# A graph layer with a routed expert layer on one Trainium2 core: the second stage written without a loop, its neighbour counts taken ahead of it

## The chip, the cores and the metric

The kernel runs on one core of one Trainium2 chip. The metric is device time in microseconds (us). A core has a matmul engine (TensorE, PE in the profile; its weight loads are PEld), a vector engine (VectorE, DVE), a scalar engine (ScalarE, ACT), GpSimd (POOL) and a queue engine for DMAs (SyncE, SP). They run side by side, each in the order of its own program, and wait for each other on semaphores. Matrix products land in eight PSUM banks, here `bankA[0..3]`, `bankT`, `bankB`, `bankC` and `bankR`.

## What is computed

```python
def _L0_gnn_ref(x, wc, wn, bias, edge_index):        # 1250 nodes, 512 channels, 41250 edges
    alpha = x @ wc
    beta = x @ wn
    sums = segment_sum(beta[dst], src);  counts = segment_sum(ones, src)
    return alpha + sums / counts[:, None] + bias

def _L0_ffn_ref(x, Wr, br, W1, b1, W2, b2):          # 8 experts, each 512 -> 512 -> 512
    probs = softmax(x @ Wr + br);  G = max(probs);  idx = argmax(probs)
    h1 = relu(x @ W1[idx] + b1[idx])
    return G[:, None] * (h1 @ W2[idx] + b2[idx])

x = x + _L0_gnn_ref(layernorm(x), wc, wn, bias, [src, dst])
x = x + _L0_ffn_ref(layernorm(x), Wr, br, W1, b1, W2, b2)
```

## The kernel before

The 1250 nodes are ten blocks of 128 (`NT` = 10). The work has three stages.

**Stage 1** (about 8 to 138 us) goes block by block. PE multiplies the normalized block with `wn` (L1163, the products `beta`) and with `wc` (L1182, `alpha`, into `bankC`), and turns the edge list into a 1280 x 1280 table of neighbour counts, `adj`, by small products of one-hot tiles (L1138, 33 tiles a block in 11 groups `g`). DVE makes the one-hot tiles (L729, L731), ACT some of them (L486). Block 0 is special: the edge list is turned on PE into `bankR` and `bankC` (L1111, L1112), and DVE's `keys(1, 3)` copies a part of it out of `bankC` (L680) before `alpha` of block 0 may overwrite that bank; PE waits for it on `keys_out` at L1180. In block 1 DVE also runs `rest_of_tables()` (L682 to L690) at group 5, whose cast of `diff` (L688) PE needs for the first `turn` (L1121) of block 1. DVE's reciprocal of the next block's deviation (L751) waits for ACT's root (L493).

**Stage 2** (about 139 to 206 us) again goes over ten blocks. `sums(i)` on PE first counts the neighbours of block i by ten one-column products (L1262), then sums their `beta` by twenty products of 512 columns (`partial`, L1201), into `bankA[0]` and `bankA[1]` in turn. Between these stand `join(i - 2)` (L1243, router logits into `bankB`) and `second_turn(i - 1)` (L1227), both behind `partial(5)`, then `router(i - 1)` (L1235) and `rank(i - 2)` (L1251, L1252). DVE's `graph_out(i)` adds the padding to the counts, takes the reciprocal (L875, L876), makes the new row block `part` (L881) and its second norm (L793 to L801); `choose` and `add_hot` (L803 to L824) pick the expert of each token. Blocks 0 to 3, 8 and 9 are written out on PE with fixed addresses; blocks 4 to 7 run in a `Fori` loop of two blocks a turn, whose addresses come from registers. DVE and ACT loop over blocks 2 to 7. When the last block is chosen, DVE turns the ranks into slots (L966 to L996). The function `warm` (L1101) issues PE work whose result isn't used.

**Stage 3** gathers the tokens of each expert by 17 indirect DMAs (L445), and for each of the 17 tiles PE turns the rows (`xs_turn`, L1355), multiplies with W1 (`up`, L1365), turns again (L1381) and multiplies with W2 (`down`, L1374). SP loads the last five slices of W2 (1 MB each, L386) when the rows of stage 2 are stored, the last of them only when the fourth gather has landed, and then `b2` (2 MB, L389), which DVE needs at L1040.

Of the kernel before, what the change touches and what calls it, by code (L numbers as in the profile page):

```python
# [37 lines left out]
EARLY = NT - 4  # L38
# [93 lines left out]
def build(nc, x, src, dst, wc, wn, bias, Wr, br, W1, b1, W2, b2, tab, out):  # L132
# [8 lines left out]
    with ctx:  # L141
# [88 lines left out]
        rcount = sb("rcount", [P, 1], f32)  # L230
        stat2 = sb("stat2", [P, 6], f32)
# [12 lines left out]
        def carve(n):  # L244
# [48 lines left out]
            b1_turned b2_loaded b2_added stairs_ready rows_kept rows_stored later_rows sent_ready at_slots  # L293
# [14 lines left out]
        w2v = w2_sb[:, :].rearrange("p (e k n) -> p e k n", e=NEXP, k=KC)  # L308

# [4 lines left out]
        def _(sp):  # L314
# [53 lines left out]
            with sp.Else():  # L368

                sp.wait_ge(s("lhs_ready"), 3)  # L370
                sp.dma_start(wide_iota, tab[:, T_COLS:]).then_inc(s("wide_loaded"), 16)
# [90 lines left out]
        def _(act):  # L462
# [132 lines left out]
            with act.If(slow == 0):  # L595
# [49 lines left out]
        def _(dve):  # L645
# [64 lines left out]
            def body(i, first=False, second=False, final=False):  # L710
# [7 lines left out]
                for g in range(NG):  # L718
# [17 lines left out]
                    if first and g == 9:  # L736
                        keys(1, 3)
# [53 lines left out]
            def second_norm(i, ch):  # L791

                ch.link(V.bn_stats(stat2[:, :], part[:, :]))  # L793
# [4 lines left out]
                ch.link(V.reciprocal(mv2[:, 1:2], std2[:, :]))  # L798
                wait_for(dve, s("xn2_turned"), i)
                V.tensor_scalar(xn[:, :], part[:, :], mv2[:, 0:1], mv2[:, 1:2], ALU.subtract, ALU.mult).then_inc(s("xn2_ready"), 1)  # L800
                V.tensor_copy(X[:, bass.ds(i, 1), H:H + 2].squeeze(1), mv2[:, :]).then_inc(s("rows_kept"), 1)  # L801

            def choose(i):  # L803

                c = Chain(dve, s("routed"), i * 5)
                of = bass.ds(i, 1)
                dve.wait_ge(s("logits_done"), i + 1)
                mine = logit[:, of, :].squeeze(1)
                c.link(V.tensor_tensor(mine, bankB[:, bass.ds(i * NEXP, NEXP)], br_b[:, :], ALU.add))
                c.link(V.tensor_reduce(top[:, of], mine, AX, ALU.max))  # L810
                at_top = eqmax[:, of, :].squeeze(1)
                c.link(V.tensor_scalar(at_top, mine, top[:, of], None, ALU.is_equal))

                c.link(V.scalar_tensor_tensor(place[:, of, :].squeeze(1), at_top, -float(NEXP - 1),
                                              not_top[:, of, :].squeeze(1), ALU.mult, ALU.add))
                c.link(V.tensor_reduce(best[:, of], place[:, of, :].squeeze(1), AX, ALU.min))
                V.tensor_scalar(hot[:, of, :].squeeze(1), iota8, best[:, of], None, ALU.is_equal).then_inc(s("chosen"), 1)

            def add_hot(i):

                dve.wait_ge(s("chosen"), i + 1)
                dve.wait_ge(s("hot_summed"), i + 1)
                V.tensor_tensor(hot_sum[:, bass.ds(i + 1, 1), :].squeeze(1), hot_sum[:, bass.ds(i, 1), :].squeeze(1),
                                hot[:, bass.ds(i, 1), :].squeeze(1), ALU.add).then_inc(s("hot_summed"), 1)  # L824
# [44 lines left out]
            with dve.If(slow == 0):  # L869
                def graph_out(i, par):  # L870

                    c = Chain(dve, s("dve_fast"), i * 4)
                    Xi = X[:, bass.ds(i, 1), 0:H].squeeze(1)
                    dve.wait_ge(s("counts_done"), i + 1)
                    c.link(V.tensor_tensor(count[:, :], bankA[2 + par][:, 0:1], padding[:, bass.ds(i, 1)], ALU.add))  # L875
                    c.link(V.reciprocal(rcount[:, :], count[:, :]))  # L876
# [4 lines left out]
                    V.scalar_tensor_tensor(part[:, :], bankA[par][:, :], rcount[:, 0:1], Xi, ALU.mult, ALU.add).then_inc(s("x1_ready"), 1)  # L881
                    dve.wait_ge(s("x1_ready"), i + 1)
                    second_norm(i, c)
                    assert c.n == 4
                graph_out(0, 0)
                graph_out(1, 1)
                with dve.Fori(1, NT // 2 - 1) as m:
                    for par in range(2):
                        choose(m * 2 + (par - 2))
                        add_hot(m * 2 + (par - 2))  # L890
                        graph_out(m * 2 + par, par)
                for i in range(NT - 2, NT):
# [3 lines left out]
                    choose(i - 2)  # L896
                    add_hot(i - 2)
                    graph_out(i, i % 2)
            with dve.Else():

                dve.wait_ge(s("lhs_ready"), 3)
# [528 lines left out]
```

## Time and profile before

| what | us |
|---|---|
| runs: median of 3 (lowest, highest) | 363.64 (362.62, 363.98) |
| the profiled execution | 363.26 |
| its span, first to last instruction | 361.5 |
| PE busy (share of the span) | 342.5 (95%) |
| DVE busy | 219.8 (61%) |
| ACT busy | 167.8 (46%) |

The span leaves out 1.76 us around the first and the last instruction. The mean granted clock of PE was 0.986 of its full speed. PE is busy in nearly every slice; what counts is where it stands idle, where its instructions come slower than they could, and who ends each wait.

### The profile page before, as it was taken

The numbers are of one execution on the slowest core, as the hardware profiler recorded it, in microseconds if no ns is written. First come the engines' busy times: TensorE is split into PE (matmuls) and PEld (weight loads), VectorE is DVE, ScalarE is ACT, GpSimd is POOL, SyncE is SP. The second block draws the span as 40 slices with busy tenths as digits, with TensorE's granted clock in tenths as the row PEclk, the third lists the DMA queues.
The fourth block names the chain that finished last, engine by engine and source line by source line (L and its number), as shares of the span: only waits on it lengthen the run. The fifth ranks groups of instructions, "written<-read, shape, count | busy, mean of one in ns | idle before, by whom it ended". The sixth has DMA issues, their size and how long they took to land.

```text
span 361.5 us, 7512 instructions
## 1 busy us (share of the span) xinstructions
PE 342.5 (95%) x1861; PEld 202.1 (56%) x1862; DVE 219.8 (61%) x852; ACT 167.8 (46%) x490; POOL 57.5 (16%) x76
## 2 busy tenths in 40 slices
PE   8699999999999999999999858999999999999983
PEld 3457576657666666777777324544544544544531
DVE  4999999999999824565567881243343343343340
ACT  3968879887988795443442300231121131121120
POOL 1300000000000039000000067522111122111121
PEclk9999999999999999999999996999999999999998
DMA  7914970000000005801001599950100000000000
GB/s 231 358 60 167 386 262 0 0 0 0 0 0 0 0 2 197 329 31 58 29 29 61 150 392 303 404 121 11 56 20 29 3 29 20 30 27 29 3 0 3
DMA packets 16417, 34.60 MB, mean 96 GB/s; under 512 B 1878, under 2 KB 2682, under 8 KB 16270
## 3 DMA queue, kind: packets, MB, share of 16 engines
q1 hardware_dynamic: 13278, 26.50, 20.5%
q0 software_dynamic: 2976, 7.68, 6.6%
q10 hardware_dynamic: 144, 0.20, 0.3%
q8 instruction: 9, 0.15, 0.2%
q14 instruction: 10, 0.08, 0.1%
HBM read 29.17 MB, written 7.09 MB: 100 GB/s over the span
## 4 chain that ended last, share of the span: by engine, by line
PE 50%; issue 30%; POOL 11%; DVE 2%; POOLq 1%; ACT 0%; DVEq 0%
PE bankA L1201 12%; PE bankA L1138 11%; PE bankC L1182 10%; PE bankB L1163 9%; POOL mid L445 5%; POOL result L454 4%; POOL taker L411 2%; PE bankR L1121 2%; PE bankA L1262 2%; PE bankT L1227 1%; PE bankT L1149 1%; PE bankR L1235 1%; PE bankA L1101 1%; PE bankB L1243 0%; POOLq L141 0%
## 5 line engine op out<-in xcount | busy, mean ns | idle before, releaser
L731 DVE TENSOR_SCALAR ring<-tabs,lists 128x280 bf16<-128x280 f16 x330 | 79.5, 285 | 1.2
L486 ACT ACTIVATE ring<-tabs,lane_half 128x128 bf16<-128x128 f16 x208 | 65.8, 395 | 0.0
L1365 PE MATMUL bankB<-w_sb,xT 128*128 x136 | 64.4, 619 | 0.9 <-ACT xT L626 0.8
L1374 PE MATMUL bankA<-w_sb,part 128*128 x136 | 61.3, 593 | 1.3 <-ACT part L633 1.3
L1201 PE MATMUL bankA<-beta,lhs 128*128 128x512 f32 x200 | 51.7, 402 | 0.0
L1138 PE MATMUL bankA<-ring 128*128 128x280 bf16 (+27 forms) x603 | 45.9, 228 | 0.0
L633 ACT ACTIVATE part<-bankC,b_col 128x128 f32<-128x128 f32 x68 | 19.4, 368 | 55.9 <-PE bankC L1381 55.9
L1138 PEld LDWEIGHTS bankA<-ring 128*128 128x128 bf16 x603 | 40.3, 97 | 2.9 <-issue 0.6
L1365 PEld LDWEIGHTS bankB<-w_sb,xT 128*128 128x128 f32 x136 | 25.6, 198 | 27.4 <-issue 27.4
L1201 PEld LDWEIGHTS bankA<-beta,lhs 128*128 128x128 f32 x200 | 35.8, 188 | 6.6
L1374 PEld LDWEIGHTS bankA<-w_sb,part 128*128 128x128 f32 x136 | 24.6, 190 | 26.4 <-issue 26.4
L1182 PE MATMUL bankC<-w_graph,xT 128*128 128x512 f32 x80 | 36.5, 599 | 2.3 <-DVE lists L680 2.3
L1032 DVE COPY hid<-bankB 128x512 f32<-128x512 f32 x17 | 11.8, 691 | 44.4 <-PE bankB L1365 44.4
L626 ACT COPY xT<-bankT 128x512 f32<-128x512 f32 x17 | 10.0, 585 | 60.5 <-PE bankT L1355 60.5
L1163 PE MATMUL bankB<-w_graph,xT 128*128 128x512 f32 x80 | 37.0, 605 | 0.0
L417 POOL TENSOR_TENSOR xrow<-xrow,bias_b 128x512 f32 x10 | 11.9, 1189 | 115.5 <-DVE xrow L707 115.1
L729 DVE TENSOR_SCALAR ring<-tabs,lane_half 128x128 bf16<-128x128 f16 x122 | 30.0, 246 | 0.4 <-ACT lane_half L508 0.2
L445 POOL DMA_INDIRECT mid<-node_rows,node_i x17 | 17.6, 1035 | 70.4 <-DVE node_i L995 65.5
L1049 DVE COPY row_at<-out_i 128x1 int32 (+1 forms) x17 | 2.6, 154 | 37.4 <-PE bankA L1374 37.4
L1182 PEld LDWEIGHTS bankC<-w_graph,xT 128*128 128x128 f32 x80 | 14.4, 190 | 17.0 <-issue 17.0
L472 ACT CAST adj<-bankR 128x512 f32 (+3 forms) x30 | 15.4, 512 | 17.7 <-PE bankR L1121 17.7
L1163 PEld LDWEIGHTS bankB<-w_graph,xT 128*128 128x128 f32 x80 | 14.4, 189 | 15.9 <-issue 14.4
(162 smaller groups left out, 366.5 us busy)
## 6 DMA issues: line engine op xcount, KB each, us to landing
w_sb<-in_L_ffn_W SPq DMA_DIRECT2D x16, 1024.0 KB, 11.9
node_rows<-xrow SPq DMA_DIRECT2D x10, 257.0 KB, 3.1
xrow<-in_x SPq DMA_DIRECT2D x9, 256.0 KB, 7.1
xrow<-in_L_ffn_b SPq DMA_DIRECT2D x1, 2048.0 KB, 13.5
w_graph<-in_L_gnn_wn SPq DMA_DIRECT2D x4, 256.0 KB, 4.8
w_graph<-in_L_gnn_wc SPq DMA_DIRECT2D x1, 1024.0 KB, 6.7
tabs<-tables POOLq DMA_DIRECT2D x1, 328.5 KB, 6.8
mid<-node_rows,node_i POOLq DMA_INDIRECT x17, 8.5
```

What stands on the lines that cost most here:

```text
L445: pool.indirect_dma_start(rows[:, j, :], None, node_rows, bass.IndirectOffsetOnAxis(ap=node_i[:, j:j + 1], axis=0), bounds_check=last_beta ...
L472: nc.scalar.copy(adj[:, bass.ds(c, 1), k * TURN * P:k * TURN * P + n].squeeze(1), bankR[:, 0:n]).then_inc(s("turned_out"), 1)
L486: last = nc.scalar.activation(ring[:, r, 0:P], iota16[:, 0:P], ACT.Sign, scale=-1.0, bias=lane_half[:, bass.ds(i * TPC + r, 1)])
L633: last = nc.scalar.activation(hidT[:, c * P:(c + 1) * P], bankC[:, c * P:(c + 1) * P], ACT.Relu, bias=b1_col[:, c:c + 1])
L729: V.tensor_scalar(ring[:, r, 0:P], iota16[:, 0:P], lane_half[:, bass.ds(i * TPC + r, 1)], 0.5, ALU.is_le, ALU.subtract)
L731: last = V.tensor_scalar(ring[:, r, P:OH], iota16[:, :], key[:, bass.ds(i * TPC + r, 1)], 1.0 if r in on_act else 2.0, ALU.is_equal, ALU.mult)
L1138: last = mm(bankA[q][:, col:col + n], ring[:, r, 0:P], ring[:, r, P + k0:P + k0 + n], start=start, stop=True, skip_group_check=True)
L1163: last = mm(bankB[:, :], xT[:, c * P:(c + 1) * P], wn_sb[:, c, :], start=c == 0, stop=c == KC - 1)
L1182: last = mm(bankC[:, :], xT[:, c * P:(c + 1) * P], wc_sb[:, c, :], start=c == 0, stop=c == KC - 1)
L1201: last = mm(bankA[par][:, :], lhs[:, par, d, :], beta[:, a, d, :], start=d == 0 and a == 0, stop=True, skip_group_check=True)
L1365: last = mm(bankB[:, :], xT[:, c * P:(c + 1) * P], w1_sb[:, bass.ds(e * (KC * H) + c * H, H)], start=c == 0, stop=c == KC - 1)
L1374: last = mm(bankA[0][:, :], hidT[:, c * P:(c + 1) * P], w2_sb[:, bass.ds(e * (KC * H) + c * H, H)], start=c == 0, stop=c == KC - 1)
```

## The change

- Stage 2 is written out on PE, DVE and ACT for all ten blocks, with fixed addresses. SP still stores the rows in a loop, and now waits for `xn2_ready`.
- The counts of all blocks are taken up front: 90 one-column products (sources 0 to 8 of all ten blocks) behind `partial(8)`, and ten more (source 9) behind the branch on the flag. They fill ten columns of `bankA[2]`; DVE makes all ten reciprocals in two instructions.
- `rank(i - 4)` stands at the head of `sums(i)`, in the place of `rank(i - 2)` at its end. `second_turn` stands one `partial` later.
- The logits go to `bankB` and `bankA[3]` in turn. Blocks 6 and 7, and blocks 8 and 9, are chosen in pairs; the lanes of blocks 0 to 4 are made in block 8, those of 5 to 7 behind block 9.
- The mean and the reciprocal deviation are written straight into the row that is stored.
- In block 0, `keys(1, 3)` stands behind group 6, not 9.
- Of the five late slices of W2, the last two wait for the second gather; before, the last one waited for the fourth.

```diff
-EARLY = NT - 4
+EARLY = NT // 2
+PAIRED = NT - 4
@@ sync
-                    sp.wait_ge(s("rows_kept"), i + 1)
+                    sp.wait_ge(s("xn2_ready"), i + 1)
...
-                if e == W2_LATE - 1:
-                    sp.wait_ge(rows_got[AHEAD - 1], 16)
+                if e == W2_LATE - 2:
+                    sp.wait_ge(rows_got[1], 16)
@@ scalar
-                block_out(0, 0, first=True)
-                block_out(1, 1)
-                with act.Fori(1, NT // 2 - 1) as m:
-                    for par in range(2):
-                        block_out(m * 2 + par, par)
-                block_out(NT - 2, 0, final=True)
-                block_out(NT - 1, 1, final=True)
+                for i in range(NT):
+                    block_out(i, i % 2, first=i == 0, final=i >= NT - 2)
@@ vector
-                    if first and g == 9:
+                    if first and g == 6:
                         keys(1, 3)
...
-                ch.link(V.reciprocal(mv2[:, 1:2], std2[:, :]))
+                V.tensor_copy(mean_rstd[:, 0:1], mv2[:, 0:1])
+                ch.link(V.reciprocal(mean_rstd[:, 1:2], std2[:, :]))
...
-                V.tensor_copy(X[:, bass.ds(i, 1), H:H + 2].squeeze(1), mv2[:, :]).then_inc(s("rows_kept"), 1)
...
+                dve.wait_ge(s("counts_done"), 2)
+                c = Chain(dve, s("dve_fast"))
+                c.link(V.tensor_tensor(counts[:, :], bankA[2][:, 0:NT], padding, ALU.add))
+                c.link(V.reciprocal(rcounts[:, :], counts[:, :]))
...
+                for i in range(NT):
+                    if 3 <= i < NT - 1:
+                        choose(i - 3, 1)
+                        add_hot(i - 3)
                     if i == NT - 2:
                         dve.wait_ge(s("ranked"), EARLY)
                         early_lanes(0, EARLY)
-                    choose(i - 2)
-                    add_hot(i - 2)
-                    graph_out(i, i % 2)
+                    if i == NT - 1:
+                        choose(PAIRED, 2)
+                        add_hot(PAIRED)
+                        add_hot(PAIRED + 1)
+                    graph_out(i)
...
-            choose(NT - 2)
+            dve.wait_ge(s("ranked"), NT - 2)
+            early_lanes(EARLY, NT - 2)
+            choose(NT - 2, 2)
             add_hot(NT - 2)
-            dve.wait_ge(s("ranked"), NT - 1)
-            early_lanes(EARLY, NT - 1)
-            choose(NT - 1)
@@ tensor
+            pe.wait_ge(s("bank_out"), NT * QB)
+            for d in range(NT - 1):
+                for i in range(NT):
+                    last = mm(bankA[2][:, i:i + 1], adj[:, d, i * P:(i + 1) * P], onesb[:, 0:1],
+                              start=d == 0 and i == 0, stop=True, skip_group_check=True)
+            last.then_inc(s("counts_done"), 1)
             pe.wait_ge(s("turned_out"), ROUNDS * NT)
...
-                def sums(i, par, first=False, second=False, late=False):
-                    for d in range(NT):
-                        last = mm(bankA[2 + par][:, 0:1], adj[:, d, bass.ds(i * P, P)], onesb[:, 0:1], start=d == 0,
-                                  stop=d == NT - 1, skip_group_check=True)
-                    last.then_inc(s("counts_done"), 1)
+                def sums(i):
+                    if i >= 2:
+                        pe.wait_ge(s("x1_ready"), i - 1)
...
+                    if i >= 4:
+                        rank(i - 4).then_inc(s("ranked"), 1)
                     pe.wait_ge(s("lhs_ready"), i + 2)
...
-                with pe.Fori(2, NT // 2 - 1) as m:
-                    for par in range(2):
-                        pe.wait_ge(s("x1_ready"), m * 2 + (par - 1))
-                        sums(m * 2 + par, par)
```

On PE, at the end of stage 1 and the head of stage 2, `TENSOR_LOAD` to `COMPARE_AND_BRANCH` being the test of the flag, before:

```order
L1121 MATMUL bankR<-diff,chunk 128x128 x2
L1201 MATMUL bankA<-beta,lhs 128x512 x4
L1257 TENSOR_LOAD flag_i
L1257 ISA x2
L1258 COMPARE_AND_BRANCH
L1262 MATMUL bankA<-onesb,adj 128x1 x10
L1201 MATMUL bankA<-beta,lhs 128x512 x2
L1262 MATMUL bankA<-onesb,adj 128x1 x10
```

and now:

```order
L1136 MATMUL bankR<-diff,chunk 128x128 x2
L1216 MATMUL bankA<-beta,lhs 128x512 x4
L1240 MATMUL bankA<-onesb,adj 128x1 x90
L1278 TENSOR_LOAD flag_i
L1278 ISA x2
L1279 COMPARE_AND_BRANCH
L1281 MATMUL bankA<-onesb,adj 128x1 x10
L1216 MATMUL bankA<-beta,lhs 128x512 x16
```

The ninety counts stand ahead of the test, and the first two blocks' sums follow each other.

On PE, from the end of one block of the loop into the next, before (the pair of the first two rows stands ten times in the program, once for each count):

```order
L1262 ISA
L1262 MATMUL bankA<-onesb,adj 128x1
...
L1265 REGISTER_ALU
L1201 MATMUL bankA<-beta,lhs 128x512 x12
L111 ISA
L1243 ISA
L1243 MATMUL bankB<-tabs,parts_sb 128x8
L1227 MATMUL bankT<-tabs,xn 128x128 x4
L1201 MATMUL bankA<-beta,lhs 128x512 x8
L1235 MATMUL bankR<-xT,wr_sb 32x128 x4
```

and now, a block of the same kind:

```order
L1273 MATMUL bankC<-hot,trib 128x8
L1274 MATMUL bankC<-hot_sum,onesb 128x8
L1216 MATMUL bankA<-beta,lhs 128x512 x12
L1265 MATMUL bankB<-tabs,parts_sb 128x8
L1216 MATMUL bankA<-beta,lhs 128x512 x2
L1248 MATMUL bankT<-tabs,xn 128x128 x4
L1216 MATMUL bankA<-beta,lhs 128x512 x6
L1256 MATMUL bankR<-xT,wr_sb 32x128 x4
```

The register rows (`ISA`, `REGISTER_ALU`) and the counts are gone from the block, the turn stands two products later, and the ranks stand first.

On DVE, in block 0 of stage 1, from group 6 on, before:

```order
L731 TENSOR_SCALAR ring<-tabs,lists 128x280 x6
L751 RECIPROCAL rstd<-std 128x1
L729 TENSOR_SCALAR ring<-tabs,lane_half 128x128
L731 TENSOR_SCALAR ring<-tabs,lists 128x280 x3
L756 TENSOR_SCALAR xn<-xrow,mv,rstd 128x512
L731 TENSOR_SCALAR ring<-tabs,lists 128x280 x3
L680 COPY lists<-bankC 128x202
```

and now:

```order
L741 TENSOR_SCALAR ring<-tabs,lists 128x280 x3
L690 COPY lists<-bankC 128x202
L741 TENSOR_SCALAR ring<-tabs,lists 128x280 x3
L761 RECIPROCAL rstd<-std 128x1
L739 TENSOR_SCALAR ring<-tabs,lane_half 128x128
L741 TENSOR_SCALAR ring<-tabs,lists 128x280 x3
L766 TENSOR_SCALAR xn<-xrow,mv,rstd 128x512
```

The copy out of `bankC` has moved ahead of nine tiles, the reciprocal and the norm.

## Rows read from the trace of the kernel before

**Rows 1.** The page, part 4: shares of the chain that ended last.

```profile
PE 50%; issue 30%; POOL 11%; DVE 2%; POOLq 1%; ACT 0%; DVEq 0%
```

**Rows 2.** Timeline of PE, blocks 0 to 2: start, duration, line, tile, count [idle before <-releaser].

```profile
17.88 3.67 PE L1182 MATMUL bankC<-w_graph,xT 128*128 128x512 f32 x8 [2.35 <-DVE lists L680]
...
27.71 0.39 PE L1121 MATMUL bankR<-diff,chunk 128*128 128x128 f16 x4
...
35.58 0.91 PE L1138 MATMUL bankA<-ring 128*128 128x120 bf16 x11
```

**Rows 3.** Timeline of DVE, blocks 0 to 2.

```profile
17.38 0.35 DVE L680 COPY lists<-bankC 128x202 f32<-128x202 f32 x1
...
24.34 0.16 DVE L751 RECIPROCAL rstd<-std 128x1 f32<-128x1 f32 x1 [0.56 <-ACT std L493]
...
26.79 0.22 DVE L688 CAST diff<-tabs 128x128 f16<-128x128 f32 x1
...
35.30 0.28 DVE L731 TENSOR_SCALAR ring<-tabs,lists 128x280 bf16<-128x280 f16 x1
```

**Rows 4.** Timeline of ACT, block 1.

```profile
22.71 0.44 ACT L465 ACTIVATE chunk<-bankA 128x320 f16<-128x320 f32 x1 [2.72 <-PE bankA L1138]
```

**Rows 5.** Busy time by stretch: stretch, length, engines' busy time, PEclk, DMA share, GB/s.

```profile
166.41:173.75 7.34, 7.27 (x48) 5.52 (x47) 4.51 (x17) 2.93 (x6) 0.00 (x0) 1.00 0.10 36
186.76:192.81 6.05, 6.05 (x53) 4.74 (x49) 5.15 (x22) 2.53 (x6) 0.00 (x0) 1.00 0.12 44
140.40:198.25 57.85, 57.64 (x400) 44.46 (x398) 37.40 (x142) 23.96 (x43) 3.90 (x4) 1.00 0.30 111
...
218.60:224.60 6.00, 6.00 (x7) 2.49 (x8) 0.00 (x0) 0.00 (x0) 4.78 (x5) 0.50 0.86 268
```

**Rows 6.** The same for line 1262 (the counts) alone: PE, PEld, PEclk, DMA.

```profile
166.41:173.75 7.34, 1.33 (x11) 0.96 (x10) 1.00 0.10 36
186.76:192.81 6.05, 0.39 (x16) 0.32 (x12) 1.00 0.12 44
```

**Rows 7.** Timeline of PE, head of stage 2.

```profile
139.32 0.40 PE L1262 MATMUL bankA<-onesb,adj 128*128 128x1 bf16 x10 [0.45 <-issue]
139.58 0.71 PE L1201 MATMUL bankA<-beta,lhs 128*128 128x512 f32 x2
140.13 0.40 PE L1262 MATMUL bankA<-onesb,adj 128*128 128x1 bf16 x10
140.40 3.01 PE L1201 MATMUL bankA<-beta,lhs 128*128 128x512 f32 x12
```

**Rows 8.** Timeline of DVE, end of stage 2 and head of stage 3.

```profile
203.24 0.18 DVE L836 TENSOR_TENSOR mid<-bankC,hot 128x24 f32<-128x24 f32 x1 [0.45 <-PE bankC L1252]
...
204.35 0.16 DVE L809 TENSOR_TENSOR mid<-bankB,br_b 128x8 f32<-128x8 f32 x1
204.55 0.16 DVE L810 TENSOR_REDUCE top<-mid 128x1 f32<-128x8 f32 x1
...
216.25 0.79 DVE L1027 TENSOR_SCALAR xn<-mid 128x512 f32<-128x512 f32 x1 [0.31 <-DMA mid<-node_rows,node_i]
...
234.66 0.75 DVE L1040 SCALAR_TENSOR_TENSOR mid<-xrow,gate_s,mid 128x512 f32<-128x512 f32 x1 [3.28 <-DMA xrow<-in_L_ffn_b]
...
236.17 0.54 DVE L1027 TENSOR_SCALAR xn<-mid 128x512 f32<-128x512 f32 x1
```

**Rows 9.** Timeline of PE, head of stage 3.

```profile
217.19 0.63 PE L1355 MATMUL bankT<-tabs,xn 128*128 128x128 f32 x4 [3.56 <-DVE xn L1027]
218.57 6.76 PE L1365 MATMUL bankB<-w_sb,xT 128*128 x8 [0.76 <-ACT xT L626]
...
226.88 3.70 PE L1365 MATMUL bankB<-w_sb,xT 128*128 x8
...
238.15 0.60 PE L1355 MATMUL bankT<-tabs,xn 128*128 128x128 f32 x4
```

**Rows 10.** The page, part 6: a DMA issue, KB, us from issue to landing.

```profile
xrow<-in_L_ffn_b SPq DMA_DIRECT2D x1, 2048.0 KB, 13.5
```

More of the change, by code:

```diff
@@ L230, in build @@
         rcount = sb("rcount", [P, 1], f32)
+        counts = sb("counts", [P, NT], f32)
+        rcounts = sb("rcounts", [P, NT], f32)
         stat2 = sb("stat2", [P, 6], f32)
@@ L803, in choose @@
[L803 to L817, printed above, removed]
+                V.tensor_scalar(xn[:, :], part[:, :], mean_rstd[:, 0:1], mean_rstd[:, 1:2], ALU.subtract,
+                                ALU.mult).then_inc(s("xn2_ready"), 1)
@@ L948, in _ @@
                 block_norm(0)
-                with dve.Fori(1, NT - 1) as i:
+                for i in range(1, NT):
                     block_norm(i)
-                    choose(i - 1)
-                    add_hot(i - 1)
-                block_norm(NT - 1)
+                    if i <= PAIRED:
+                        choose(i - 1, 1)
+                        add_hot(i - 1)
+                    if i == PAIRED + 2:
+                        choose(PAIRED, 2)
+                        add_hot(PAIRED)
+                        add_hot(PAIRED + 1)
                 dve.wait_ge(s("ranked"), NT - 2)
@@ L1258, in _ @@
             with pe.If(slow == 0):
-                def sums(i, par, first=False, second=False, late=False):
-                    for d in range(NT):
-                        last = mm(bankA[2 + par][:, 0:1], adj[:, d, bass.ds(i * P, P)], onesb[:, 0:1], start=d == 0,
-                                  stop=d == NT - 1, skip_group_check=True)
-                    last.then_inc(s("counts_done"), 1)
+                for i in range(NT):
+                    last = mm(bankA[2][:, i:i + 1], adj[:, NT - 1, i * P:(i + 1) * P], onesb[:, 0:1], start=False,
+                              stop=True, skip_group_check=True)
@@ L1265, in sums @@
+                last.then_inc(s("counts_done"), 1)
+                def sums(i):
+                    if i >= 2:
+                        pe.wait_ge(s("x1_ready"), i - 1)
+                    if i == NT - 1:
+                        pe.wait_ge(s("dve_route"), 1)
+                    if i >= 4:
+                        rank(i - 4).then_inc(s("ranked"), 1)
                     pe.wait_ge(s("lhs_ready"), i + 2)
-                    for d in range(NT - 1 if first else 0, NT):
-                        last = partial(d, par)
-                        if d == HB and not first and not second:
+                    for d in range(NT - 1 if i == 0 else 0, NT):
+                        last = partial(d, i % 2)
+                        if d == HB and i >= 2:
@@ L1269, in sums @@
                             join(i - 2)
-                        if d == HB and not first:
+                        if d == HB + 1 and i >= 1:
                             second_turn(i - 1)
                     last.then_inc(s("sums_done"), 1)
-                    if not first:
+                    if i >= 1:
                         router(i - 1)
-                    if not first and not second:
-                        if late:
-                            pe.wait_ge(s("dve_route"), 1)
-                        rank(i - 2).then_inc(s("ranked"), 1)
@@ L1279, in _ @@
                 pe.wait_ge(s("b1_ready"), 1)
-                sums(0, 0, first=True)
-                sums(1, 1, second=True)
-                for i in range(2, 4):
-                    pe.wait_ge(s("x1_ready"), i - 1)
-                    sums(i, i % 2)
-                with pe.Fori(2, NT // 2 - 1) as m:
-                    for par in range(2):
-                        pe.wait_ge(s("x1_ready"), m * 2 + (par - 1))
-                        sums(m * 2 + par, par)
-                for i in range(NT - 2, NT):
-                    pe.wait_ge(s("x1_ready"), i - 1)
-                    sums(i, i % 2, late=True)
+                for i in range(NT):
+                    sums(i)
@@ L1293, in _ @@
+                rank(PAIRED).then_inc(s("ranked"), 1)
+                rank(PAIRED + 1).then_inc(s("ranked"), 1)
                 join(NT - 2)
@@ L1298, in _ @@
                 router(NT - 1)
-                rank(NT - 2).then_inc(s("ranked"), 1)
                 join(NT - 1)
@@ L1321, in _ @@
                 pe.wait_ge(s("b1_ready"), 1)
-                second_turn(0)
-                router(0)
-                join(0)
-                with pe.Fori(1, NT) as i:
+                for i in range(NT):
                     second_turn(i)
@@ L1328, in _ @@
                     join(i)
-                    rank(i - 1).then_inc(s("ranked"), 1)
+                for i in range(NT - 2):
+                    rank(i).then_inc(s("ranked"), 1)
             pe.nop()
             warm(bankA[0], 5)
+            rank(NT - 2)
             rank(NT - 1)
```

76 lines of the change are left out of this document (42 added, 34 removed).

## Prediction, written before the changed kernel ran

> **What bounds the kernel now.** I read the chain that ended last first: half of it is PE, and "issue", which is mostly stage 3 with its own loop, is the next [rows 1]. In stage 1 the chain runs over PE without a break from the alpha products of block 0 on, and these wait 2.35 us for DVE's copy out of the bank [rows 2]; the copy itself stands at 17.38 on DVE [rows 3]. In stage 2 I read the busy time by blocks. PE is busy 57.64 of 57.85 us, so it sets the pace, but its blocks are not equally long: a block written out takes 6.05 us, one in the loop up to 7.34 [rows 5]. The ten counts alone take 0.39 us in the one and 1.33 us in the other [rows 6]. No other engine is near the bound there: DVE 37.40 and ACT 23.96 of 57.85 us [rows 5]. In stage 3 PE waits 3.56 us for the first gathered rows, and its next eight products take 6.76 us at half the granted clock, where the same products later take 3.70 [rows 5, 9].
>
> **Block 0.** The copy moves ahead of the nine tiles, the reciprocal and the norm, to about 15.0, so alpha no longer waits for it. At most the whole wait goes, 2.35 us [rows 2]; at least nothing, if another wait takes its place. Two do, in part. First, the turn of block 1 needs the cast of `diff`, which ends at 26.79 + 0.22 = 27.01 [rows 3], and PE does the turn at 27.71 [rows 2]. DVE reaches that cast sooner only by the 0.56 us that it waits for ACT's root [rows 3], which stands behind the evacuation of a bank that PE filled late [rows 4]; with PE earlier that wait goes, and the cast ends at 26.45. So the turn comes 27.71 - 26.45 = 1.26 us sooner, not 2.35. Second, group 1 of block 2: its last tile ends at 35.30 + 0.28 = 35.58 on DVE [rows 3], now 0.56 sooner, 35.02. PE starts these eleven products at 35.58 [rows 2], now 34.32, and five of the eleven come first (5 x 0.08 = 0.4, from 0.91 / 11 [rows 2]), so it waits 35.02 - 34.72 = 0.3 us. I take 1.26 - 0.3 = **0.95 us** gained, between 0 and 2.35. The moved copy delays DVE's groups 7 and 8 by 0.35 us; alpha's 3.67 us on PE cover that.
>
> **Stage 2, the blocks.** A written-out block takes 6.05 us [rows 5], of which its ten counts are 140.40 - 140.13 = 0.27 us, read where partial sums follow them [rows 7]. Without counts a block is 5.78 us. Nine blocks lie between 140.40 and 198.25; the last ends without counts, and I keep its 198.25 - 192.81 = 5.44 [rows 5]. After: 8 x 5.78 + 5.44 = 51.68 us, against 57.85: 6.17 less. Most of this is the loop's: its blocks lose their register work (1.33 against 0.39 us in the longest [rows 6]) and what the branch back costs. I leave out that the first three blocks have no ranks (some 0.1 us each at most). The ranks at the head of a block ask for a choice that DVE made in the block before, and DVE has 5.78 us for some 4.5 us of work (37.40 over nine blocks is 4.2), so nothing new is waited for; the turn stands one product later, which gives DVE 0.5 us more for the norm. The extra one-element copy ahead of the reciprocal costs DVE under 0.1 us, inside that margin. SP's row store, now behind `xn2_ready`, comes no later.
>
> **Stage 2, its head.** The counts don't vanish: 90 of them stand ahead of the flag's test, where all PE work is on the path. At 27 ns each (0.27 us for ten [rows 7]) that is 2.43 us. Block 1's ten, which stood at 140.13, go from there (0.27), block 0's ten stay as the ten behind the test, and the 0.45 us of the test itself is kept [rows 7]. So the first full block begins 2.43 - 0.27 = 2.16 us later. The table is complete but for source 9 there, and the reciprocals take DVE two short instructions that end beside PE's two partial sums (0.71 us [rows 7]). The nearest rows for a longer run are ten counts at 27 ns, the eleven tile products at 0.91 / 11 = 83 ns [rows 2], and the loop's ten at 133 ns [rows 6]. I take 27 ns, since the ten at 139.32 start after an idle PE and behind a branch, so nothing had been made ready for long, and they still take 0.40 us [rows 7]. Net of stage 2: -6.17 + 2.16 = **-4.0 us**.
>
> The Trainium skill ("TensorE: Matmul & The Clock Gate", Part 1, "Wait — 56ns, not 53.3ns?") puts the floor of a small product's start-to-start at about 25 ns, but says the sequencer may need about 62 ns for each where it decodes in microcode. By that figure, an estimate, ninety would take 5.6 us. The ten-count rows agree with the floor; no row here shows ninety in a run.
>
> **The tail of stage 2.** Before, DVE makes lanes from 203.24 on, after a 0.45 us wait for a rank, and so starts the last choice at 204.35 [rows 8]. Now the lanes stand ahead of the last join and the choice of blocks 8 and 9 can begin some 0.45 us sooner, but has one more addition (0.20 us, from 204.35 to 204.55 [rows 8]) and `add_hot` (another 0.2 to 0.25) ahead of PE's rank. I take 0, between -0.3 and +0.3.
>
> **Head of stage 3.** With only three W2 slices ahead of the first gather, its rows land sooner. DVE waits just 0.31 us for them [rows 8]; before that it is busy with its own chain. So **0.3 us** is the gain, between 0 and 0.31.
>
> **Sum.** 0.95 + 4.0 + 0.3 = 5.25 us. The profiled execution took 363.26 and would take 358.0; from the median of the runs, 363.64, it is 358.4. I forecast **358.2 us**. Its own range, from the bounds of block 0 (1.4 below, 0.95 above) and the tail and gather (0.3 each way), is 356.4 to 359.6. A measurement of this kernel can tell about 0.5% from no change, 361.8 to 365.5 around the median.
>
> **Rivals.**
> - *The front counts run slower than ten do.* At 75 ns (between the 83 ns of the tile products, which are longer, and the counts') they cost 90 x 0.048 = 4.3 us more: 362.5, no change that can be told. For it: nothing shows ninety in a run. Against it: ten behind a branch.
> - *They run at the loop's 133 ns, so the kernel gets slower.* 90 x (133 - 27) = 9.5 us more: 367.7. It decides from (365.5 - 358.2) / 90 + 27 = 108 ns a count. For it: the only slow counts in the trace are at that pace [rows 6]; against it: those have a register row each, and these have none.
> - *The clock falls at the head of stage 2.* Three us of one-column products (2.43 + 0.45 + 0.27, with an idle piece) may look like rest. In stage 3 a fall cost 6.76 - 3.70 = 3.06 us [rows 9]: 361.3. Against it: 2.35 us without any product in block 0 [rows 2], and counts of 1.33 us at a clock of 1.00 [rows 6].
> - *The clock doesn't fall in stage 3.* The wait ahead of it gets 0.31 us shorter; if that is enough, 3.06 us come back: 355.1.
> - *`b2` comes late.* Before, it and the 1 MB ahead of it took 13.5 us [rows 10], 4.5 us a MB. DVE got it at 234.66 and made the rows that PE turns at 238.15 by 236.17 + 0.54 [rows 8, 9]: 1.44 us to spare, 1.13 after the gain. Now two slices stand ahead of it, issued some 3 us sooner, when the second gather lands, near 218: 218 + 4 x 4.5 = 236.0, 1.3 later, a wait of 0.2 us. At a tenth less rate it is 237.8 and a wait of 2.0: 360.2.
>
> **How the numbers follow.** Forecast 0.65; front counts at 75 ns 0.08; at 133 ns 0.05; clock falls in front 0.08; clock stays up in stage 3 0.06; `b2` late 0.08. The range 356.2 to 361.5 takes in the forecast, `b2` and the fall in front (0.81) and leaves out the rest. Faster by over 0.5%: 0.65 + 0.08 + 0.06 + 0.08 = 0.87; within 0.5%: 0.08; slower: 0.05.
>
> **What would show it.** In the changed profile: alpha of block 0 at about 15.6 with no wait, and a wait of DVE's cast ahead of the first turn; a run of 90 counts of about 2.4 us with a granted clock of 1.00; blocks of 5.8 us each, all alike; DVE waiting for PE's sums in each of them; the first gathered rows normalized as soon as DVE is free. Wrong it is if the run of counts takes over 4 us, if blocks stay above 6 us, or if PE stands idle in stage 3 after its second tile.

## The result: slower by 1.3%, and the profile after

| | before | changed |
|---|---|---|
| median of 4 runs each (lowest, highest), us | 363.38 (362.62, 363.98) | 367.87 (366.61, 370.44) |
| ratio to before, 95% interval | | 1.0134 (1.0076 to 1.0192) |
| the profiled execution, us | 363.26 | 367.97 |
| its span, us | 361.5 | 366.2 |
| mean granted clock of PE | 0.986 | 0.972 |

The forecast was 358.2 us, with a range of 356.2 to 361.5 and a chance of 0.05 for slower. The time lies outside it and on the other side. Stages 1 and 2 gave 2.98 us of the 4.95 that were forecast for them; what made the kernel slower stands behind them. The account goes by landmarks of PE, each as its start after less its start before:

| landmark on PE | before | changed | shift so far | this stretch | forecast |
|---|---|---|---|---|---|
| the ten counts behind the flag | 139.32 | 140.77 | +1.45 | +1.45 | +1.48 |
| end of stage 2's sums (last router) | 198.21 | 195.23 | -2.98 | -4.43 | -6.44 |
| turn of the first gathered rows | 217.19 | 220.94 | +3.75 | +6.73 | -0.3 |
| second tile's products with W1 | 226.88 | 229.30 | +2.42 | -1.33 | 0 |
| turn of the fourth tile's rows | 238.15 | 242.23 | +4.08 | +1.66 | 0 |
| end | 363.26 | 367.97 | +4.71 | +0.63 | 0 |

The first forecast is 2.43 - 0.95 us, the second -6.17 - 0.27, since block 1's ten counts stood behind the first landmark. The starts of before are in [rows 7, 9], but for the last router's, from PE's timeline of the kernel before (start, us, what, as in all timelines here):

```profile
198.21 0.43 PE L1235 MATMUL bankR<-xT,wr_sb 128*32 128x128 f32 x8
```

and of the changed kernel:

```profile
195.23 0.42 PE L1256 MATMUL bankR<-xT,wr_sb 128*32 128x128 f32 x8
```

The page of the changed kernel has, in its parts 4 and 3, the chain that ended last and the queue that brings code (packets, MB, share of 16 engines):

```profile
PE 46%; issue 32%; POOL 11%; DVE 4%; POOLq 1%; ACT 0%; DVEq 0%
...
q8 instruction: 10, 0.16, 0.2%
```

"issue" has grown from 30% [rows 1] to 32%. Ten packets of code make 0.16 MB, so 16 KB each.

**Block 0.** Timeline of PE, blocks 0 to 2 of the changed kernel (in brackets the idle time before and what ended it):

```profile
15.21 3.65 PE L1197 MATMUL bankC<-w_graph,xT 128*128 128x512 f32 x8
...
21.81 0.56 PE L1153 MATMUL bankA<-ring 128*128 128x10 bf16 x5 [0.64 <-DVE ring L741]
26.58 0.40 PE L1136 MATMUL bankR<-diff,chunk 128*128 128x128 f16 x4 [0.68 <-DVE diff L698]
...
35.15 0.56 PE L1153 MATMUL bankA<-ring 128*128 128x10 bf16 x5 [0.16 <-DVE ring L741]
```

Against [rows 2]: alpha starts at 15.21 without a wait, and the two waits that the prediction put in its place are there, at the turn (26.58, forecast 26.45) and at a group of block 2 (0.16 us, forecast 0.3); one of 0.64 us at 21.81 was not named.

**Head of stage 2.** Timeline of PE there:

```profile
137.83 2.40 PE L1240 MATMUL bankA<-onesb,adj 128*128 128x1 bf16 x90
140.77 0.42 PE L1281 MATMUL bankA<-onesb,adj 128*128 128x1 bf16 x10 [0.54 <-issue]
141.06 5.33 PE L1216 MATMUL bankA<-beta,lhs 128*128 128x512 f32 x16
```

Busy time by stretch of the changed kernel, columns as in [rows 5]:

```profile
137.82:140.23 2.41, 2.41 (x91) 2.32 (x90) 0.00 (x0) 0.76 (x1) 2.32 (x3) 1.00 0.73 178
...
142.00:144.00 2.00, 2.00 (x6) 1.55 (x5) 1.56 (x4) 1.26 (x1) 1.37 (x2) 0.50 1.05 399
...
183.84:189.75 5.91, 5.91 (x40) 4.50 (x39) 4.66 (x20) 2.50 (x5) 0.00 (x0) 1.00 0.12 45
200.85:207.83 6.98, 0.00 (x1) 0.01 (x1) 1.51 (x9) 1.13 (x2) 0.00 (x0) 0.59 0.95 322
```

The ninety counts take 2.40 us at a granted clock of 1.00. Behind the test the clock stands at 0.50 (142 to 144), and the sixteen partial sums take 5.33 us. One of the ten blocks takes 5.91 us, with PE busy throughout.

**Tail of stage 2.** The third part of the account is one row. Timeline of PE, from the last join on:

```profile
200.46 0.39 PE L1265 MATMUL bankA<-tabs,parts_sb 128*128 128x8 f32 x2 [0.39 <-ACT parts_sb L606]
207.83 2.32 PE L1116 MATMUL bankA<-onesb 128*128 128x512 bf16 x5 [6.98 <-issue]
...
212.87 0.40 PE L1356 MATMUL bankC<-mid,chunk 128*128 128x17 f16 x10
...
220.94 0.63 PE L1368 MATMUL bankT<-tabs,xn 128*128 128x128 f32 x4 [2.91 <-DVE xn L1042]
222.34 5.39 PE L1378 MATMUL bankB<-w_sb,xT 128*128 x8 [0.77 <-ACT xT L636]
...
229.30 3.70 PE L1378 MATMUL bankB<-w_sb,xT 128*128 x8
...
242.23 0.66 PE L1368 MATMUL bankT<-tabs,xn 128*128 128x128 f32 x4 [0.98 <-DVE xn L1042]
243.20 3.69 PE L1387 MATMUL bankA<-w_sb,part 128*128 x8 [0.31 <-issue]
```

Timeline of DVE, the same place:

```profile
202.56 0.17 DVE L837 TENSOR_TENSOR hot_sum<-hot_sum,hot 128x8 bf16<-128x8 bf16 x1 [0.28 <-DVE hot L830]
...
210.32 0.17 DVE L984 TENSOR_SCALAR tiles_i<-bankC 128x8 int32<-128x8 f32 x1 [7.44 <-PE bankC L1349]
...
220.25 0.54 DVE L1042 TENSOR_SCALAR xn<-mid 128x512 f32<-128x512 f32 x1
...
240.13 0.75 DVE L1055 SCALAR_TENSOR_TENSOR mid<-xrow,gate_s,mid 128x512 f32<-128x512 f32 x1 [6.32 <-DMA xrow<-in_L_ffn_b]
```

PE does nothing from 200.85 to 207.83 and waits for no other engine: DVE had the choice ready at 202.73 and then waits 7.44 us for PE. The warm products at 207.83 are the first work behind the branch that isn't taken, which the taken path jumps over. The DMA queues at that time, in the view of 204 to 206 us:

```profile
q1 hardware_dynamic: 405, 0.80, 102.6%
q8 instruction: 1, 0.02, 3.3%
```

A 16 KB load of code runs there beside W2 slices that fill all engines. The second loss is that of `b2`. Timeline of SP's queue, and part 6 of the page (KB, us to landing):

```profile
199.22 21.43 SPq L401 DMA_DIRECT2D w_sb<-in_L_ffn_W  x5
220.70 0.50 SPq L404 DMA_DIRECT2D xrow<-in_L_ffn_b  x1
```

```profile
xrow<-in_L_ffn_b SPq DMA_DIRECT2D x1, 2048.0 KB, 18.6
```

`b2` took 18.6 us instead of 13.5 [rows 10], and DVE waited 6.32 us for it instead of 3.28 [rows 8]; PE's wait of 0.98 us at 242.23 is behind that. Of the 1.66 us of that stretch the wait makes 1.15, with the products behind it that no longer overlap; 0.5 stand at the first tile's `down` (233.68), where the profile names no cause. Of the last 0.63 us of the account half is the 0.31 us at 243.20; the rest I did not trace.

### The profile page after: what moved, and what is told of

It is laid out like the page before. It is cut to its first block, busy times and chain, and to the rows that moved or that the text cites. A ratio compares the mean times of both kernels' runs of the same rounds, so it can differ in the third digit from the quotient of the medians.

```text
span 366.2 us, 7260 instructions
## 1 busy us (share of the span) xinstructions
PE 340.9 (93%) x1861; PEld 200.7 (55%) x1862; DVE 211.7 (58%) x824; ACT 168.1 (46%) x490; POOL 57.2 (16%) x76
## 4 chain that ended last, share of the span: by engine, by line
PE 46%; issue 32%; POOL 11%; DVE 4%; POOLq 1%; ACT 0%; DVEq 0%
PE bankA L1216 14%; PE bankA L1153 9%; PE bankB L1178 8%; PE bankC L1197 8%; POOL mid L460 5%; POOL result L469 4%; DVE ring L741 2%; PE bankA L1116 2%; POOL taker L426 2%; PE bankR L1136 1%; PE bankT L1248 1%; PE bankR L1256 1%; PE bankT L1164 1%; DVE ring L739 1%; PE bankA L1240 1%
## 5 line engine op out<-in xcount | busy, mean ns | idle before, releaser
L1378 PE MATMUL bankB<-w_sb,xT 128*128 x136 | 63.1, 608 | 0.9 <-ACT xT L636 0.8
L1216 PE MATMUL bankA<-beta,lhs 128*128 128x512 f32 x200 | 54.9, 415 | 0.0
L1116 PE MATMUL bankA<-onesb 128*128 128x512 bf16 x59 | 17.5, 452 | 8.0 <-issue 7.0
## 6 DMA issues: line engine op xcount, KB each, us to landing
xrow<-in_L_ffn_b SPq DMA_DIRECT2D x1, 2048.0 KB, 18.6
```

Source lines behind the costliest of these rows:

```text
L1116: mm(bank[:, :], onesb[:, :], onesb[:, :].unsqueeze(1).broadcast_to([P, H // P, P]), start=True, stop=True)
L1216: last = mm(bankA[par][:, :], lhs[:, par, d, :], beta[:, a, d, :], start=d == 0 and a == 0, stop=True, skip_group_check=True)
L1378: last = mm(bankB[:, :], xT[:, c * P:(c + 1) * P], w1_sb[:, bass.ds(e * (KC * H) + c * H, H)], start=c == 0, stop=c == KC - 1)
```

## The experiments

The theory: the idle time is a jump to code that isn't loaded. The branch that isn't taken was a loop and is now written out for ten blocks, so what stands behind it lies further on; the load starts at the jump and stands behind W2's traffic. The rival: something in the new stage 2 itself. Beside it stand three smaller questions: `b2`, the clock at the head, the length of a block.

**1. The branch that isn't taken made short again.** In the changed kernel; the slow branch then lacks eight blocks, the taken path is whole.

```diff
             with pe.Else():
-                for i in range(NT):
+                for i in range(2):
...
-                for i in range(NT - 2):
+                for i in range(2):
```

> The changed kernel with the branch that isn't taken made shorter on PE: its ten written-out turns, routers and joins and its eight ranks stand two times each (nothing of the computation that these inputs run is left out). Theory A, code loading: PE's 6.98 us of idle at the end of stage 2 is the wait for the code behind the jump over that branch; with the target nearer it is already there, the idle goes to under 0.5 us, the ranks come about 4.5 us sooner or more, and the kernel takes 361 to 364 us. Rival B, something in the data (the pair's choice, a rank, a semaphore): the idle stays near 7 us and the time near 367.9.

Measured: 364.05 us, 1.001 (0.9987 to 1.0033). Timeline of PE behind the jump:

```profile
200.41 1.25 PE L1116 MATMUL bankA<-onesb 128*128 128x512 bf16 x5
...
202.33 0.17 PE L1273 MATMUL bankC<-hot,trib 128*128 128x8 bf16 x1 [0.32 <-DVE hot_sum L837]
```

The idle time is gone, by an edit of code that never runs. About 4.5 us come back by the two ratios (1.0134 less 1.001), 3.8 by the medians; the time is just above the expected 361 to 364 us. Not all seven do: with the tail 7 us sooner, `down` of the first tile waits for its W2 slice, as PE's timeline in stage 3 shows:

```profile
229.36 5.18 PE L1387 MATMUL bankA<-w_sb,part 128*128 x8 [3.49 <-DMA w_sb<-in_L_ffn_W]
```

**2. The same branch made long in the kernel before.**

```diff
-                with pe.Fori(1, NT) as i:
+                for i in range(1, NT):
```

> The kernel before with one edit: PE's untaken branch written out for all ten blocks, where it was a loop. The taken work is unchanged. Theory (the jump's landing place isn't loaded any more): PE stands idle for 3 to 8 us at the warm products behind the branch, while DVE's ranks wait for PE, and the kernel is slower by 2 to 6 us (366 to 370). Rival (the idle time belongs to the new stage 2, not to the length of the branch): no idle time there, time as before, 363.4.

Measured: 370.20 us, 1.0157 (1.0118 to 1.0196). Timeline of PE:

```profile
203.42 0.39 PE L1243 MATMUL bankB<-tabs,parts_sb 128*128 128x8 f32 x2 [0.25 <-ACT parts_sb L591]
211.42 2.31 PE L1101 MATMUL bankA<-onesb 128*128 128x512 bf16 x5 [7.61 <-issue]
```

One line of untaken code in the old kernel, and the same hole stands in the same place, 7.61 us. The rival is out: stage 2's new form isn't needed for it.

**3. The W2 slices issued behind the ranks.** One wait more on SP in the changed kernel:

```diff
+            sp.wait_ge(s("ranked"), NT - 1)
```

> The changed kernel with one wait more on SP: the late W2 slices are issued only when PE has done the last rank but one, that is behind the idle time. Theory (the idle time is a 16 KB load of code that stands in line behind 3 MB of W2): without the slices the load lands in 1 to 2 us and PE's idle time shrinks from 7.0 to 1.5 to 3.5 us; what W2 loses shows as a wait in stage 3. Rival (the idle time is the branch's own, whatever the DMAs do): 6 to 7 us remain.

Measured: one execution, 368.58 us. Timeline of PE:

```profile
202.36 2.31 PE L1117 MATMUL bankA<-onesb 128*128 128x512 bf16 x5 [3.19 <-issue]
...
234.37 5.39 PE L1388 MATMUL bankA<-w_sb,part 128*128 x8 [3.68 <-DMA w_sb<-in_L_ffn_W]
```

The queues in the view of 199 to 202.4 us:

```profile
DMA packets 2, 0.02 MB, mean 7 GB/s; under 512 B 0, under 2 KB 0, under 8 KB 0
```

One of the two packets is PE's 16 KB of code. With the queues quiet the jump costs 3.19 us, so of the 6.98 some 3.8 are W2's. What W2 lost came back as a wait of 3.68 us in stage 3.

**4. Short branch with nothing left out, W2 as before the change.** The blocks of the slow branch in a loop, the last slice of W2 behind the fourth gather:

```diff
-                for i in range(NT):
+                tail_of(0)
+                tail_of(1)
+                with pe.Fori(1, NT // 2 - 1) as m:
+                    for par in range(2):
+                        tail_of(m * 2 + par, par)
+                tail_of(NT - 2)
+                tail_of(NT - 1)
...
-                if e == W2_LATE - 2:
+                if e == W2_LATE - 1:
...
-                    sp.wait_ge(rows_got[1], 16)
+                    sp.wait_ge(rows_got[AHEAD - 1], 16)
```

> The changed kernel with the branch that isn't taken on PE shortened again (its blocks in a loop, nothing left out), and with the five late slices of W2 waiting as before the change (the last one for the fourth gather). Theory (a jump over a long untaken branch lands in code that must be fetched, behind the W2 slices; and the two slices behind the second gather make b2 and W2 late): no idle time of PE at the warm products behind the branch (under 0.5 us), and no wait of over 1 us for W2 or b2 in stage 3. From the run with the short branch, 364.05 us, less its wait of 3.49 us for W2: about 360.5; if the clock doesn't fall at the head of stage 2, 1.5 us less, 359. Rival (the idle time goes only because the branch's work was cut short, or because W2's order decides where the load falls): the idle time of about 7 us comes back and the time is 366 to 367.

Measured: 361.40 us, 0.9924 (0.9896 to 0.9952). No idle time at the jump, and no wait of PE that is put down to W2. PE still waits 1.05 us for rows that need `b2`, just over what was expected, and the clock at the head of stage 2 fell. A smaller hole is new. Timeline of PE:

```profile
205.69 0.17 PE L1378 MATMUL bankC<-mid,chunk 128*128 128x17 f16 x1 [1.06 <-DVE mid L1006]
208.15 0.37 PE L1378 MATMUL bankC<-mid,chunk 128*128 128x17 f16 x9 [2.28 <-issue]
```

The queues in the view of 205.6 to 208.2 us:

```profile
q1 hardware_dynamic: 503, 1.00, 101.9%
q8 instruction: 1, 0.02, 2.6%
```

Ten equal products break in two after the first, with one packet of code in the hole. So it seems that the end of a loaded piece costs time as well, beside W2; experiment 10 tries that.

**5. The old W2 order in the changed kernel alone, and 6. the new order in the kernel before alone.** The edit of 5 is the last two pairs of lines above; that of 6 is the same the other way.

> The changed kernel with the late slices of W2 as before: four at once, the fifth behind the fourth gather. Theory: PE's two waits in stage 3 (0.98 us for rows that need b2, and some tenths by the weights) go, worth 1.5 to 2.3 us there. Under code loading (A) the idle at the end of stage 2 stays, at 6 to 9 us, since four slices stand ahead of the code instead of three; under B it stays at 7.0 us. Time 365.5 to 367.5 us.

> The kernel before with the W2 part of the change alone: the last two of the five late slices wait for the second gather, where the last one waited for the fourth. The prediction's step: the first gathered rows are normalized 0.3 us sooner, 363.1. Rival, from the run of the changed kernel with the old order (its wait of 6.32 us for b2 at the first addition of b2, and the products behind it, were gone): b2 is later, DVE waits 1 to 3 us longer for it than the 3.28 us of before, and the kernel is slower by 0.5 to 2.5 us, 364 to 366.

Measured: 366.86 us, 1.0075 (1.0042 to 1.0108) for 5; 367.46 us, 1.0083 (1.0052 to 1.0115) for 6. In 5 PE still stands idle at the jump, and its wait for rows that need `b2` is 0.55 us, not gone as expected. Timeline of PE in 5:

```profile
205.99 2.31 PE L1116 MATMUL bankA<-onesb 128*128 128x512 bf16 x5 [6.95 <-issue]
```

Timeline of 6, PE and then DVE:

```profile
17.72 5.37 PE L1182 MATMUL bankC<-w_graph,xT 128*128 128x512 f32 x8 [2.31 <-DVE lists L680]
...
233.25 5.39 PE L1374 MATMUL bankA<-w_sb,part 128*128 x8 [2.72 <-DMA w_sb<-in_L_ffn_W]
```

```profile
239.39 0.75 DVE L1040 SCALAR_TENSOR_TENSOR mid<-xrow,gate_s,mid 128x512 f32<-128x512 f32 x1 [8.49 <-DMA xrow<-in_L_ffn_b]
```

By itself the new order costs 3.0 us (1.9 to 4.2), more than the 0.5 to 2.5 expected: PE waits 2.72 us for W2, and DVE 8.49 for `b2` instead of 3.28. The step "head of stage 3, 0.3 us gained" has the wrong sign. The first row shows something else, of which more below.

**7. Block 0's keys alone**, in the kernel before.

```diff
-                    if first and g == 9:
+                    if first and g == 6:
```

> The kernel before with the copy of the keys moved behind group 6 alone. By the trace of the changed kernel stage 1 ends 0.87 us sooner with it: 362.5 us if nothing gives it back. Rival: what follows in stage 2 or 3 (the rows' gather, the late weights) sets the end, and the time is the same within 0.3 us.

Measured: 362.07 us, 0.9941 (0.9923 to 0.996). Timeline of PE:

```profile
26.64 0.40 PE L1121 MATMUL bankR<-diff,chunk 128*128 128x128 f16 x4 [0.68 <-DVE diff L688]
...
138.52 0.40 PE L1262 MATMUL bankA<-onesb,adj 128*128 128x1 bf16 x10 [0.46 <-issue]
```

The ten counts come 139.32 - 138.52 = 0.80 us sooner than in [rows 7], near the forecast's 0.95. By the ratio the gain is 0.0059 x 363.9 = 2.1 us (1.5 to 2.8), more than that.

**8. The counts spread** in tens between the partial sums ahead of the flag, first in the changed kernel, then, as experiment 9, in the kernel of experiment 4. A kernel is called by the number of its experiment from here on.

```diff
-            for d in range(NT - 1):
-                for i in range(NT):
...
-            last.then_inc(s("counts_done"), 1)
+            counts_from(8).then_inc(s("counts_done"), 1)
```

Each other `counts_from(d)`, the ten counts of source d, stands behind an earlier partial sum.

> The changed kernel with the ninety counts not in one run but in tens between the partial sums ahead of the flag. Theory: the run of one-column products let PE's clock fall to half for 3.4 us; spread, the granted clock stays 1.00 at the head of stage 2, and the first full block ends 1.2 to 1.7 us sooner; the rest, the 7 us of idle too, is as in the changed kernel: 366 to 366.7 us. Rival: the fall came from the short idle at the flag's test, and is there again, with no gain.

> The run before this one in the list (short untaken branch with nothing left out, W2 as before), and the ninety counts in tens between the partial sums that stand ahead of the flag. Theory (a long run of one-column products with the idle test behind it lets the clock fall at the head of stage 2; spread out, it doesn't): granted clock 1.00 there, the sixteen partial sums behind the test in 3.9 us and not 5.3, and the time 1 to 1.5 us under that run where its clock falls: 357.5 to 359. Rival (the spread saves nothing of itself): the same time within 0.5 us.

Measured: 366.18 us, 1.0081 (1.0042 to 1.012), and 360.02 us, 0.9899 (0.9868 to 0.993). The time of 8 is within what was expected, that of 9 is 1 us above it. In both profiles the sixteen products behind the test take 3.88 us. Timeline of PE in kernel 9:

```profile
141.00 3.88 PE L1216 MATMUL bankA<-beta,lhs 128*128 128x512 f32 x16
```

With the counts in one run they took 5.33 in the changed kernel, 5.36 in experiment 1 and 5.50 in 4, but 3.88 in 3 and 5. So the clock falls there in three of five profiles, and in none of the four of a spread kernel (8 to 11); that is too few to say that the spread keeps it up. Nor do these runs part the two theories, since the spread also takes away the idle time at the test (0.54 us in the changed kernel, under 0.1 in 8 and 9). Kernels 4 and 9, which ran side by side, differ by 1.4 us in the median, in intervals that overlap.

**10. Code moved by ten instructions.** Kernel 9 with five warm products in the branch that isn't taken.

```diff
+                warm(bankA[0], 5)
                 rank(0).then_inc(s("ranked"), 1)
                 with pe.Fori(1, PAIRED) as i:
```

> The fastest run so far (short untaken branch, counts spread, W2 as before: 360.02 us) with five warm products written into the untaken branch, where they never run; they move the code behind the branch by ten instructions. That run still has 2.07 us of PE idle between the first and the second of the ten products that make slots, at a load of code. Theory (the load is due where a 16 KB piece of the program ends, at a fixed place of the code): ten instructions earlier the piece ends within the seven warm products ahead, the load is covered by them and by the 1.06 us that PE waits for DVE there, the ten products run in one piece with less than 0.5 us idle, and the time is 1.5 to 2 us lower: 358 to 358.5. Rival (the idle time belongs to those products or to their operands): it stays at 2 us, and the time at 360.

Measured: 361.13 us, 0.9911 (0.988 to 0.9942). Timeline of PE from the last join on, in kernel 9 and then in this one:

```profile
199.06 0.39 PE L1272 MATMUL bankA<-tabs,parts_sb 128*128 128x8 f32 x2 [0.38 <-ACT parts_sb L606]
...
204.31 0.17 PE L1385 MATMUL bankC<-mid,chunk 128*128 128x17 f16 x1 [1.06 <-DVE mid L1006]
206.55 0.38 PE L1385 MATMUL bankC<-mid,chunk 128*128 128x17 f16 x9 [2.07 <-issue]
```

```profile
198.47 0.39 PE L1272 MATMUL bankA<-tabs,parts_sb 128*128 128x8 f32 x2 [0.38 <-ACT parts_sb L606]
...
200.99 1.02 PE L1116 MATMUL bankA<-onesb 128*128 128x512 bf16 x4
205.95 1.46 PE L1116 MATMUL bankA<-onesb 128*128 128x512 bf16 x3 [3.94 <-issue]
207.21 0.46 PE L1386 MATMUL bankC<-mid,chunk 128*128 128x17 f16 x10
```

The place moved as forecast, out of the ten products and into the seven warm ones, so it is a place in the code and not those products. The price didn't stay: 3.94 us instead of 2.07, and no gain. The trace has the reason in PE's packet of code. It starts 5.24 us after the last join in kernel 9 (at 204.30) and 5.09 us after it in this one (at 203.56), and PE goes on 1.24 and 1.31 us after its end. In the changed kernel it starts 4.86 us after the last join, in the kernel before, which has no hole there, 4.95, and in experiment 3, with quiet queues, 0.98. So the load goes by the jump and by W2's traffic, and not by the place where PE runs out of code: both holes end 7.5 us after the last join, and the sooner PE comes to the end of its piece, the longer it stands.

**11. The turn one partial sooner**, in kernel 9.

```diff
-                        if d == HB + 1 and i >= 1:
+                        if d == HB and i >= 1:
```

> The same fastest run with second_turn one partial sooner, behind the join as before the change. Theory (the 0.1 us by which a block is longer than forecast is the price of two partial sums standing alone between join and turn): blocks of 5.8 us instead of 5.9, the nine together 0.9 us shorter, the time 359.1. Rival (DVE's norm isn't ready there): PE waits ahead of each turn, and blocks are as long or longer.

Measured: 357.95 us, 0.9846 (0.9803 to 0.989), the fastest of all and below both kernels. Busy time of one block:

```profile
184.82:190.59 5.77, 5.77 (x40) 4.50 (x38) 4.38 (x17) 1.66 (x4) 0.00 (x0) 1.00 0.12 46
```

A block takes 5.77 us instead of 5.91; ahead of the first turn PE waits 0.37 us for DVE, and not later. From the ten counts to the last router it is 52.58 us instead of the 53.09 of kernel 9, so 0.5 us net. By the ratios of kernels 9 and 11, each against the kernel before beside it, the gain is 0.0053, 1.9 us; in the profiles the clock at the first tile of stage 3 differs too (its eight products take 5.39 and 3.70 us), so most of it is not the blocks.

## Why the prediction was wrong

- **Block 0** held: by itself it gave 0.80 us in the profile against 0.95, with the two waits that were named.
- **The front counts** held: 2.40 us for ninety is 27 ns each, the forecast's figure. The rivals at 75 and 133 ns are out. The Trainium skill's floor of about 25 ns ("TensorE: Matmul & The Clock Gate", Part 1, "Wait — 56ns, not 53.3ns?") agrees; the 62 ns that it gives for a product decoded in microcode was not seen.
- **The blocks** were mis-sized by little: up to 5.91 us each for 5.78, since the turn splits the eight partial sums behind the join into two and six; with the turn sooner they took 5.77 (experiment 11). Of the 6.44 us forecast between the ten counts and the end of the sums 4.43 came; 5.33 - 3.88 = 1.45 of the rest is the fallen clock, and the other 0.6 is mainly the blocks.
- **The clock at the head of stage 2** was a rival with 0.08, at 3.06 us. It happened in the profiled execution, at 1.45. Its argument "against" was the wait of 2.35 us in block 0 at a clock of 1.00 (eight products in 3.67 us [rows 2]), one execution. In experiment 6 the same wait, 2.31 us, is followed by eight alpha products of 5.37 us instead of 3.67: the same place falls in some executions and not in others. This may also be the rest of the 2.1 us of experiment 7, which takes that wait away; no run here shows it.
- **The tail of stage 2** is the step that failed: "I take 0, between -0.3 and +0.3". Only DVE's and PE's products were counted there, and the jump over the branch was put at nothing without a reason. The change writes that branch out too; a line that the diff touches and that never runs was read as free. It cost 6.98 us of idle PE, shown from both sides by experiments 1 and 2. The Trainium skill has the mechanism ("Runtime: NRT & Kernel Launch", Instruction fetch mechanics): code comes in 16 KB pieces, the next one while the last is executed, and a taken branch out of what is loaded stalls for a fetch. The trace agrees, with its 16 KB packets; the prices are this case's, 3.19 us with quiet DMA queues and 6.63 to 7.61 beside W2. The Trainium skill, in that section, has a crossing from one piece into the next mostly hidden. Nine of the changed kernel's ten packets agree, with no hole beside them; soon behind the jump, beside W2, it doesn't hold: 1.65 to 3.94 us in experiments 4, 9, 10 and 11. There the measurement decides.
- **The head of stage 3** had the wrong sign. The first gathered rows did come sooner (in experiment 6 8.07 us behind the products that make slots, for 8.73 before) and were normalized without a wait in the changed kernel (220.25). But `b2` and the last slices of W2 come later, which was the rival "`b2` comes late", priced at a wait of 0.2 to 2.0 us. Alone the new order costs 3.0 us (experiment 6). The rival assumed 4.5 us a MB for what stands ahead; `b2` took 18.6 us, not 13.5, and W2 itself, not named in the rival, was waited for (experiments 1, 3 and 6). In the changed kernel the jump hides most of this: PE's wait of 0.98 us lies within the rival's price, and from the hole's end to the fourth tile's turn it is 34.40 us, with the old order 33.45 (experiment 5), so 0.95 us go with the order in these two profiles. The ratios differ by more, 0.0059 or 2.1 us, in intervals that overlap, but in the profile of 5 the clock at the head of stage 2 stayed up, which is 1.45 us.
- The 1.33 us that came back at the first tile of stage 3 are a shorter fall of the clock there, 5.39 us for 6.76, and were in no part of the sum.
- **The chances.** Slower had 0.05, all of it on slow counts. No rival asked what the longer program costs, so the range could not hold the time. The sign that it named for "wrong", PE idle in stage 3 behind the second tile, is there (0.98 us at 242.23), but small beside the jump. With the branch short, W2 as before, the counts spread and the turn sooner, the kernel runs at 357.95 us, close to the forecast, but in part by luck. Its last join comes at 198.21, 5.24 us sooner than before (203.45), and in kernel 9, without the sooner turn, 4.39; forecast for stages 1 and 2 were 4.95, so that gain is there in the main. But the eight products of the first tile also ran at the full clock in its profile, 3.70 us for 6.76 before, which the prediction had as a rival with 0.06 and not in its sum.
- **A sum.** From 358.2 the bounds of the terms give 356.5 to 359.8, not 356.4 to 359.6; nothing hangs on it.

## What to carry to other kernels

When code is written out, look at the branches that don't run: what lies behind them is jumped to, and if it isn't loaded the jump can cost what a stage's tuning gains: here 3.19 us, and over twice as much with bulk loads in flight. Look for "issue" idle time right behind a branch and for a packet of the instruction queue beside it. A bulk load that is allowed to start sooner delays everything that is queued behind it, so follow the last transfer to its reader, and price a clock that fell once from more than one execution.

## What the runs showed of the hardware

- A jump to code that isn't loaded stopped PE for 3.19 us with quiet DMA queues and for 6.63 to 7.61 us beside W2's slices (the changed kernel and experiments 2, 3, 5 and 8).
- Soon behind that jump the end of a 16 KB piece stopped PE for 1.65 to 3.94 us beside W2 (experiments 4, 9, 10 and 11), and the place moved with the code by ten instructions. The packet itself started 4.6 to 5.4 us after the last join in every kernel with W2 in flight, and 0.98 us after it with quiet queues.
- The same code had its granted clock at 0.50 in one profile and at 1.00 in another: sixteen products in 5.33 to 5.50 us (the changed kernel, experiments 1 and 4) or 3.88 (3 and 5), eight alpha products in 5.37 (experiment 6) or 3.67 (the kernel before).
